# A feed-forward prologue in 28 streamed steps of 512 tokens, with products in three rounded parts

### What does this kernel compute?

```python
xn = _layernorm(x)                                   # 1024 x 512
x + attn(xn) + ffn(xn)

# ffn
inter = xf @ c1_w.T @ c2_w.T                         # 512 -> 16 -> 1792
blk = inter.reshape(B * T, 56, 32)
idx = argmax(blk, axis=-1) + arange(0, 1792, 32)     # one unit in each block of 32
h = relu(einsum('bkm,bm->bk', w1[idx], xf))
out = einsum('bk,bkm->bm', h, w2t[idx])

# attn, the part whose sums stand in the prologue
dt = softplus(dt + dt_bias)
A_cumsum = cumsum(-exp(A_log) * dt)                  # within chunks
```

### Which lines change?

The layer now goes by 28 steps, each a block of 128 hidden units for 512 tokens (14 blocks for each half of the tokens). The weight blocks w1 and w2 of a step are streamed through three buffers of 256 KB, split into a rounded part (ScalarE) and a rest (GpSimd), and both products of a step are three F32R products of 512 columns for each former one. The inward product puts units on the partitions, so that the hidden units need no transpose; the mask is made with tokens on the partitions, in bf16, and transposed instead. The hidden units are split in two parts as well. The running sums of dt, their transposes and the tables stand between the steps (`steps_one`, `steps_two`, `CUM`, `PERM`), and some scratch writes are issued by ScalarE. The outward sums of a half stay in PSUM over its 14 steps.

```diff
-        w1s = sb(ctx, "w1s", [P, KT, INTER])
-        w2s = sb(ctx, "w2s", [P, FT, HID])
+        mask = sb(ctx, "mask", [P, 2, CH, P], BF16)
+        maskT = sb(ctx, "maskT", [P, 2, TH], BF16)
+        hm = sb(ctx, "hm", [P, 2, TH])
+        hmp = sb(ctx, "hmp", [P, 2, 2, TH], F32R)
+        wxp = sb(sets, "wxp", [P, 2, 2, KT, P], F32R)
...
+            for i in range(AHEAD, 2 * STEPS):                       # SyncE
+                sp.wait_ge(s_lo, i - AHEAD + 1)
+                sp.dma_start(wxs[:, i % AHEAD], source(i)).then_inc(d_f[i % AHEAD], 16)
...
+            def low(i):                                             # GpSimd
+                pool.wait_ge(s_hi, i + 1)
+                pool.tensor_tensor(wxp[:, i % 2, 1], wxs[:, i % AHEAD], wxp[:, i % 2, 0], ALU.subtract).then_inc(s_lo, 1)
+            def low_hidden(n):
+                pool.wait_ge(s_hh, n + 1)
+                if n >= 2:
+                    pool.wait_ge(s_o, n - 1)
+                pool.tensor_tensor(hmp[:, n % 2, 1], hm[:, n % 2], hmp[:, n % 2, 0], ALU.subtract).then_inc(s_hl, 1)
+            for n in range(STEPS):
+                low_hidden(n)
+                low(item2(n))
+                if n + 2 < STEPS:
+                    low(item1(n + 2))
...
+            def high(i):                                            # ScalarE
+                act.wait_ge(d_f[i % AHEAD], 16 * (i // AHEAD + 1))
+                if i == 2:
+                    act.wait_ge(s_in, 1)
+                elif i > 2 and i % 2:
+                    act.wait_ge(s_in, (i - 1) // 2 + 1)
+                elif i > 2:
+                    act.wait_ge(s_o, (i - 2) // 2)
+                act.activation(wxp[:, i % 2, 0], wxs[:, i % AHEAD], ACT.Copy).then_inc(s_hi, 1)
+            for n in range(STEPS):
+                high_hidden(n)
+                high(item2(n))
+                if n + 1 < STEPS:
+                    copy_mask(n + 1)
+                if n + 2 < STEPS:
+                    high(item1(n + 2))
...
+            for n in range(STEPS):                                  # VectorE
+                if n + 2 < STEPS:
+                    pick(n + 2)
+                if n + 1 < STEPS:
+                    hidden_units(n + 1)
+                steps_one(n)
+                steps_two(n)
+                if n == FT - 1:
+                    add_up(0)
+            add_up(1)
...
+            def inward(n):                                          # TensorE
+                half, i = n // FT, item1(n)
+                pe.wait_ge(s_lo, i + 1)
...
+                for kk in range(KT):
+                    for a, b in ((0, 0), (0, 1), (1, 0)):
+                        last = pe.matmul(halfbank(n), wxp[:, i % 2, a, kk, :], xnp[:, half, b, kk, :],
+                                         start=kk == 0 and a + b == 0, stop=kk == KT - 1 and a == 1)
+                last.then_inc(s_in, 1)
+            def outward(n):
+                half, f, i = n // FT, n % FT, item2(n)
+                pe.wait_ge(s_lo, i + 1)
+                pe.wait_ge(s_hl, n + 1)
...
+                for c in range(CH):
+                    for a, b in ((0, 0), (0, 1), (1, 0)):
+                        last = pe.matmul(total(half * CH + c), hmp[:, n % 2, a, c * P:(c + 1) * P], flat[b],
+                                         start=f == 0 and a + b == 0, stop=f == FT - 1 and a == 1)
+                last.then_inc(s_o, 1)
+            inward(0)
+            gate(1)
+            turn(0)
+            for n in range(STEPS):
+                if n + 2 < STEPS:
+                    gate(n + 2)
+                if n + 1 < STEPS:
+                    inward(n + 1)
+                    turn(n + 1)
+                if n == 0:
+                    pe.wait_ge(s_v, 2)
+                outward(n)
+                if CUM <= n < CUM + NT:
+                    cumulate(n)
+                if PERM <= n < PERM + NT:
+                    turn_sums(n)
```

More of the change, by code:

```diff
@@ L40 @@
 BLK = 32
-NB = INTER // BLK
 RANK = 16
 FT = INTER // P
-FN = INTER // 4
+NBT = P // BLK
+STEPS = 2 * FT
+CUM = 8
+PERM = 16
 TABS = 3
@@ L141, in prologue @@
         tot = sb(ctx, "tot", [P, NT, NH])
-        tabs = sb(ctx, "tabs", [P, G, TABS, CH, HG])
+        csT = sb(ctx, "csT", [P, NT, P])
+        csE = sb(ctx, "csE", [P, NT, P])
+        tabs = sb(ctx, "tabs", [P, HALVES, G, TABS, CH, HG])
         csb = sb(ctx, "csb", [P, PARTS, L], BF16)
         s_hid = [sem(f"p_hid{t}") for t in range(NT)]
-        s_w = {k: sem(f"p_w_{k}") for k in ("w1", "w2a", "w2b", "c", "dt")}
+        s_wc, s_wdt = sem("p_wc"), sem("p_wdt")
+        d_f = [sem(f"p_f{b}") for b in range(AHEAD)]
         s_spill = sem("p_spill")
         s_const = sem("p_const")
+        s_pool = sem("p_pool")
         s_bn = sem("p_bn")
@@ L189, in normed, with total, item1, item2 @@
             return (xnz if t < CH else xn1)[:, :, (t % CH) * P:(t % CH + 1) * P]
+        def total(t):
+            return banks[1 + t % CH // 2][:, (t % 2) * HID:(t % 2 + 1) * HID]
+        def item1(n):
+            return 2 * n - 1 if n else 0
+        def item2(n):
+            return 2 * n + 2 if n < STEPS - 1 else 2 * n + 1
+        def source(i):
+            if i == 0:
+                return w1[0]
+            n = STEPS - 1 if i == 2 * STEPS - 1 else (i + 1) // 2 if i % 2 else i // 2 - 1
+            return w1[n % FT] if i % 2 and i < 2 * STEPS - 1 else w2[n % FT]
+        def halfbank(n):
+            return inner[:, (n % 2) * TH:(n % 2 + 1) * TH]
         block = ctx.enter_context(nc.Block())
@@ L196, in _ @@
                 sp.dma_start(residual(t), hidden[t * P:(t + 1) * P, :]).then_inc(s_hid[t], 16)
[L197 to L207, removed]
+            sp.dma_start(c1s[:], c1).then_inc(s_wc, 16)
+            sp.dma_start(c2s[:], c2).then_inc(s_wc, 16)
+            for i in range(AHEAD):
+                sp.dma_start(wxs[:, i], source(i)).then_inc(d_f[i], 16)
+            sp.dma_start(wdts[:], wdt).then_inc(s_wdt, 16)
+            sp.dma_start(dtb[:], bc(dt_bias, 0, [P, NH])).then_inc(s_wdt, 16)
+            sp.dma_start(aneg[:], bc(a_log, 0, [P, NH])).then_inc(s_wdt, 16)
             sp.dma_start(cws[:].rearrange("p g t k -> p g (t k)"), cw).then_inc(d_const, 16)
@@ L213, in _ @@
                              ).then_inc(d_const, 16)
[L215 to L224, removed]
+            for i in range(AHEAD, 2 * STEPS):
+                sp.wait_ge(s_lo, i - AHEAD + 1)
+                sp.dma_start(wxs[:, i % AHEAD], source(i)).then_inc(d_f[i % AHEAD], 16)
+            for k in range(AHEAD):
+                last = max(i for i in range(2 * STEPS) if i % AHEAD == k)
+                sp.wait_ge(s_lo, last + 1)
+                sp.dma_start(wxs[:, k], wp[0, k]).then_inc(d_w[k], 16)
             sp.wait_ge(s_add, NT)
@@ L242, in _ @@
                       allow_small_or_imprecise_dtypes=True).then_inc(s_const, 1)
[L244 to L263, removed]
@@ L271, in _ @@
[L271 to L283, removed]
+            pool.wait_ge(s_const, 4)
@@ L289, in _ @@
             act.activation(rstd[:], mv[:, :, 1], ACT.Sqrt, bias=epsc[:, 0:1]).then_inc(s_std, 1)
[L290 to L294, removed]
-            for half in range(HALVES):
+            for half in range(HALVES):
+                for c in range(CH):
+                    t = half * CH + c
+                    act.wait_ge(s_xt, t + 1)
+                    act.activation(normed(t),
+                                   banks[t % 2][:, 0:HID].rearrange("p (k c) -> p k c", k=KT),
+                                   ACT.Copy).then_inc(s_xnT, 1)
@@ L330, in _ @@
-            tables(0)
-            for t in range(NT):
-                for n, b in enumerate((1, 0)):
-                    act.wait_ge(s_ht, 2 * t + n + 1)
-                    if t:
-                        act.wait_ge(s_o, t)
-                    act.activation(hmT[:, 7 * b:7 * b + 7, :],
-                                   banks[b][:, 0:7 * P].rearrange("p (f c) -> p f c", f=7),
-                                   ACT.Copy).then_inc(s_htc, 1)
-                if t == 0:
-                    tables(1)
+            copy_mask(0)
@@ L342, in _, with pick @@
         @block.vector
         def _(dve):
+            def pick(n):
+                half = n // FT
+                b = n % 2
+                inter = gates.rearrange("p (n e) -> p n e", e=BLK)
+                many = [P, CH * NBT, BLK]
+                dve.wait_ge(s_gate, n + 1)
+                dve.tensor_reduce(mx[:, 0, :], inter, AX.X, ALU.max).then_inc(s_m, 1)
+                dve.wait_ge(s_m, 4 * n + 1)
+                dve.tensor_tensor(sel[:], inter, bc(mx[:, 0, :], 2, many), ALU.is_equal).then_inc(s_m, 1)
+                dve.wait_ge(s_m, 4 * n + 2)
+                dve.tensor_tensor(sel[:], sel[:], bc(ramp[:], 1, many), ALU.mult).then_inc(s_m, 1)
+                dve.wait_ge(s_m, 4 * n + 3)
+                dve.tensor_reduce(mx[:, 1, :], sel[:], AX.X, ALU.max).then_inc(s_m, 1)
+                dve.wait_ge(s_m, 4 * n + 4)
+                if n >= 2:
```

(174 more changed lines are left out.)

313 lines of the change are left out of this document (171 added, 142 removed).

### What did one profiled run look like?

The page is one execution under the profiler, slowest core; times in us unless marked ns, Lnnn a source line. Parts: engine busy times, 40 slices in busy tenths (PEclk is TensorE's granted clock), DMA queues, the critical chain, the costliest instruction groups (busy, mean ns, idle before and its releaser), DMA issues.

```text
span 2092.9 us, 25895 instructions
## 1 busy us (share of the span) xinstructions
PE 2008.9 (96%) x9552; PEld 1342.4 (64%) x9552; DVE 1604.7 (77%) x2303; ACT 906.8 (43%) x1225; POOL 454.8 (22%) x382
## 2 busy tenths in 40 slices
PE   6699988999999999999999999999999999999987
PEld 3344446666666676767676666666666666666654
DVE  6545434687878787878787989898988889898976
ACT  3100004645454545454545445454545454545431
POOL 1400003222222222222222222222222222222210
PEclk9899999999999999999999999999999999999998
DMA  5100004223131414131413242222323232323210
GB/s 211 41 15 0 0 20 131 73 61 110 60 115 47 129 46 124 47 116 54 119 56 119 81 132 89 80 80 79 104 72 110 76 109 76 104 72 109 77 61 21
DMA packets 77356, 168.96 MB, mean 81 GB/s; under 512 B 13088, under 2 KB 19360, under 8 KB 76720
## 3 DMA queue, kind: packets, MB, share of 16 engines
q1 hardware_dynamic: 55792, 103.60, 16.2%
q10 hardware_dynamic: 21440, 63.71, 10.1%
HBM read 157.05 MB, written 10.22 MB: 80 GB/s over the span
## 4 chain that ended last, share of the span: by engine, by line
PE 63%; DVE 13%; issue 7%; ACT 1%; POOL 0%; DVEq 0%; POOLq 0%; ACTq 0%
PE bank L731 31%; PE bank L823 17%; DVE conv L1056 4%; PE bank L762 4%; DVE conv L1060 4%; PE bank L749 4%; PE bank L784 3%; PE bank L774 2%; PE bank L791 2%; ACT conv L910 1%; DVE xdec L1149 1%; DVE ya L1121 1%; DVE ys L1172 1%; DVE xdt L1146 1%; DVE M L1164 1%
## 5 line engine op out<-in xcount | busy, mean ns | idle before, releaser
L731 PE MATMUL bank<-xnp,wxp 128*128 128x512 f32 x3456 | 866.1, 403 | 22.4 <-DVE conv L1060 11.4
L731 PEld LDWEIGHTS bank<-xnp,wxp 128*128 128x128 f32 x3456 | 640.0, 189 | 183.0 <-POOL wxp L1016 31.1
L1016 POOL TENSOR_TENSOR wxp<-wxs,wxp 128x512 fp32r<-128x512 f32 x288 | 383.0, 1332 | 1158.4 <-ACT wxp L903 1158.4
L823 PE MATMUL bank<-wos,gT 128*128 128x512 f32 x1024 | 451.9, 594 | 2.6 <-DVE gT L1137 2.6
L1056 DVE SCALAR_TENSOR_TENSOR conv<-bank,cws,conv 128x509 f32<-128x509 f32 (+2 forms) x480 | 358.0, 746 | 21.9 <-ACT conv L910 10.5
L823 PEld LDWEIGHTS bank<-wos,gT 128*128 128x128 f32 x1024 | 190.4, 191 | 218.0 <-issue 215.1
L910 ACT ACTIVATE conv<-bank,cbs,cws 128x512 f32<-128x512 f32 x160 | 124.2, 776 | 304.8 <-PE bank L731 304.8
L903 ACT ACTIVATE wxp<-wxs 128x512 fp32r<-128x512 f32 x288 | 179.1, 622 | 20.8 <-PEq L719 17.4
L1164 DVE SCALAR_TENSOR_TENSOR M<-M,gb 128x1024 f32<-128x1024 f32 x128 | 169.9, 1328 | 7.5 <-DVE gb L1156 0.5
L918 ACT ACTIVATE gT<-bank 128x512 f32<-128x512 f32 x128 | 76.3, 596 | 196.6 <-PE bank L731 195.9
L934 ACT ACTIVATE xT<-conv 128x512 f32<-128x512 f32 x160 | 100.0, 625 | 113.2 <-DVE conv L1060 85.0
(11 more groups left out here) (131 smaller groups left out, 1971.9 us busy)
## 6 DMA issues: line engine op xcount, KB each, us to landing
wxs<-wp SPq DMA_DIRECT2D x288, 256.0 KB, 2.7
wos<-wout ACTq DMA_DIRECT2D x64, 512.0 KB, 5.8
ecs<-ecs_scratch ACTq DMA_DIRECT2D x112, 256.0 KB, 4.1
state_scratch<-S SPq DMA_DIRECT2D x8, 512.0 KB, 2.9
S<-state_scratch SPq DMA_DIRECT2D x8, 512.0 KB, 3.8
w1s<-w SPq DMA_DIRECT2D x1, 3584.0 KB, 14.2
w2s<-w SPq DMA_DIRECT2D x2, 1792.0 KB, 20.1
out<-acc SPq DMA_DIRECT2D x8, 256.0 KB, 3.2
```

The costliest lines, as they stand in the source:

```text
L731: last = pe.matmul(bank(k), wxp[:, k % 2, a, kk, :], xnp[:, half, b, kk, :], start=kk == 0 and a + b == 0, stop=kk == KT - 1 and a == 1)
L823: last = pe.matmul(Y[:, 512:512 + HID], gT[u % 2][:, t, tokens(q)], wos[:, t, :], start=t == 0, stop=t == XT - 1)
L1016: pool.tensor_tensor(wxp[:, k % 2, 1], wxs[:, k % AHEAD], wxp[:, k % 2, 0], ALU.subtract).then_inc(w_lo, 1)
```

### How fast was the old version?

| what | value |
|---|---|
| median of 3 runs | 2098.9 us |
| profiled execution, its own time | 2094.91 us |
| its span | 2092.9 us |
| busy in the span: TensorE, VectorE, ScalarE, GpSimd | 96%, 77%, 43%, 22% |
| last outward product of the prologue ends | 308.3 us |
| first product of the scan starts | 317.5 us |
| 20 to 40 us: TensorE busy, granted clock | 16.69 us, 1.00 |
| 40 to 60 us | 17.31 us, 1.00 |
| 60 to 80 us | 5.73 us, 0.59 |
| 80 to 120 us | 39.18 us, 0.95 |
| 120 to 160 us | 39.54 us, 1.00 |
| VectorE, one mask operation or reduction over 448 elements in fp32 | 0.62 us |
| VectorE, the same over 1792 elements | 2.0 to 2.2 us |
| VectorE, hidden units times mask, 896 elements | 1.09 us |
| ScalarE, rounded part of a weight block, 512 elements | 0.62 us |

### What happened to the run time?

Run time went down by 1.6%.

The changed kernel takes 2064.99 us, the median of 4 runs (2063.74 to 2068.35), beside 2098.61 us for the kernel before (2095.41 to 2099.51). The ratio is 0.9841 with a 95% interval of 0.9827 to 0.9856, so the gain is 33.6 us. The profiled execution has a span of 2062.3 us, 30.6 us under that of before.

The account below looks back on a forecast made before the run. TensorE was taken to bound the feed-forward prologue: 42 + 28 x 7.0 + 8 for sums' products + 8 for stalls, about 254 us against 308.3. With 2 us for final additions, about 51 us gained: 2048 us, range 2036 to 2065.

Parts of the forecast that it names:

- The forecast's own terms: Prologue end moves from 308.3 to about 254 us, four final additions cost 2 us more; gain given as about 51 us.
- TensorE bounds the prologue, and its work per step times 28 sets the time: Feed-forward prologue: TensorE's step of 7.0 us (5.8 products, 0.9 gates, 0.3 transposes) times 28, plus what stands ahead and behind.
- Removing the hole between 60 and 80 us brings time: Prologue: the stretch where sums were computed, TensorE busy 5.7 of 20 us at granted clock 0.59, is removed.
- The stalls: Between steps: hand-overs have one to three us of slack, so only steps with extra sums stall, 5 to 12 us total.
- the sums' own products: TensorE's products for the sums, put at 8 us in the prologue's total.
- an average step: Engines behind TensorE fit under a 7.0 us step: GpSimd 4.0 us, VectorE about 3.8, ScalarE about 2.5.
- The 28 steps with their start: Prologue: steps start at about 42 us, as transposes, c1 and wdt products stay, then take 28 x 7.0 us.
- the gap: Between last outward product and scan: the four final additions now come together, 2 us more.
- The strongest way to the other side: Chain ScalarE rounding, GpSimd subtraction, TensorE, with two wxp slots, sets a 10 us step: 84 us more, kernel 2132 us.

### Why was the prediction right in direction and too large?

The forecast was 2048 us, 51 us faster; measured were 2065.0 us and 33.6 us. The stretch from 0 to the last outward product was forecast at 254 us and took 276.15 us. (The forecast's own terms, 308.3 less 254 less 2 us, give 52.3 us rather than 51.)

**What brought the gain.** The main cause is the new order of the work: TensorE hardly stands still any more. With the steps in the new order but all products in fp32 the kernel already took 2072.7 us, 26.3 us under the kernel before. In the stretch from the first inward to the last outward product, TensorE's idle time fell from 20.5 to 1.2 us, and its busy time from 249.6 to 241.7 us. The three rounded products added only about 8 us to that gain (2072.7 to 2065.0; 6.3 us by the end of the last outward product).

**TensorE bounds the prologue, and its work per step times 28 sets the time.** Right for the work, not for the waits. A step without waits took 7.17 us where 7.0 were forecast: 5.89 us for its two groups of rounded products (5.8 forecast), 1.08 for the gates (0.9) and 0.20 for the transposes of the mask (0.3). For the same steps with one fp32 product in place of three rounded ones, TensorE was busy for 241.7 of 242.9 us.

**Removing the hole between 60 and 80 us brings time.** Right, but the hole was not what the forecast took it for. It put it down to the running sums, and gave it no price of its own. Of the 20.5 us of idle time before, about 4 us lay around the sums and 13.2 us behind them, where TensorE waited for VectorE to make the mask and hidden units of the first tile of tokens. With the gates two steps ahead, in smaller pieces, a wait of 1.2 us at the first step is what is left of it. This is read from the traces; no run moved only the sums, or only the gates.

**Where the rounded products' gain went.** They made 26.2 us less of TensorE's busy time, and waits gave 19.7 us of it back. Rounded products need two parts of every operand, made by ScalarE and GpSimd, which is 4 us of GpSimd's time in a step of 7.2 us.

**The stalls, put at 5 to 12 us in all with 8 in the sum.** This is the step that failed: they took about 30 us. From the first gate of the steps (45.39 us) to the end of the last outward product are 230.8 us; 195.1 us of it are steps (28 x 7.17, less the 5.6 us that the last ones lack), 5.4 us are the sums' own products, and the rest, 30.2 us, are stalls. The waits on record are 19.5 us, and five product groups behind waits or at the start ran 1.4 to 1.6 us longer each, 7.6 us, at a granted clock that fell as low as 0.50 (238.6 to 240.9 us). Most of the last 3 us is 0.2 us at each of the 11 waits, as an outward product without a wait starts 0.2 us before the transposes ahead of it end.

The forecast looked at an average step, in which GpSimd (4.0 of 7.0 us), VectorE (3.8) and ScalarE (2.5) fit; measured were 4.1, 4.7 and 2.5 us, and those still fit. What it did not do is place the extra work in their queues, and its range for the stalls came from no row. GpSimd works its queue in order, so 5.5 us of subtraction for the second half of the tokens in step 0, and 19 us of mask building for the scan in steps 1 to 6, stood ahead of the part that the next outward product needed. VectorE's 6.5 us reciprocal made the hidden units late in the same way, and ScalarE's table load and exponentials did so in a late step. With GpSimd's extra work put ahead of the steps the kernel took 2056.7 us; with seven of the operations on dt narrowed to an eighth, which leaves out most of that part of the sums, 2059.5 us; with both, 2051.8 us. So 13.2 us of the 17 us between forecast and result lay in that side work. The same count gives stalls of about 16 us in that last kernel, still twice the 8 us of the sum: 7.7 us of waits, nearly all in the late steps and the last one, and about 6 us of slower product and gate groups.

**The slow clock behind a wait.** The forecast had no term for it. It is 7.6 us of the stalls.

**The other terms.** The 28 steps with their start were 42 + 196 us and came to 45.4 + 195.1 us, 2.5 us more. The steps started later, since their first gates waited 1.2 us for VectorE and the c1 products ran partly at the lower clock (5.30 instead of 3.60 us, granted clock 0.68). The sums' own products were put at 8 us and took 5.4 us, 2.6 us less. So these cancel, and the 22 us by which the stretch was longer are the stalls. The kernel missed by 17 us only, because the medians differ by 3.0 us more than the two profiled executions do, the rest being the 1.3 us of the forecast's sum and 0.5 us at the gap: from the last outward product to the scan it grew by 1.5 us, where 2 were forecast. The scan kept its time, as forecast.

**The strongest way to the other side,** a step of 10 us set by the chain from ScalarE over GpSimd to TensorE, did not come. It did come in small: in the last step, which has no inward product to cover the chain, every variant with rounded products waited 1.8 us, and in the late steps, where a copy of the sums ties ScalarE to the previous outward product, the slack was near nothing. Spreading the late extra work over more steps gained only 1.1 us (2051.8 to 2050.7 us, with runs that overlap).

What stays open: why the clock fell after some waits and not after longer ones, and what the late steps would gain if ScalarE rounded the hidden units before it copied the sums. No run tried either. Nor did a run give the kernel before its first tile's gates earlier and leave the rest, which would show how much of the gain needs the new steps at all.

### What carries over to other kernels?

When a product is split into cheap parts, price the making of the parts on the queue that makes them, step by step with all the side work that stands between, and not as an average share: here 26 us of saved product time became 6 to 8. Side work of an in-order engine belongs where that engine is idle; GpSimd was idle for 16.7 us ahead of its first weight block and for 21.7 us ahead of its first part of the hidden units. A short wait costs more than its length when the matrix engine's clock falls behind it: the step with the 3.5 us wait was 5.3 us longer than one without. And look at what a hole waits for before giving it a name: the one in the kernel before stood next to the sums, and 13.2 us of it were the first tile's mask.

### What did the runs show of the hardware?

Twelve F32R products (rounded operands, three for each former product) of 512 columns took 12 x 0.243 = 2.9 us, and the four fp32 products in their place 3.54 us, a ratio of 0.82. So three rounded products save less than a fifth over one in fp32.

VectorE and GpSimd hold each other up. VectorE's multiplication of two tensors in SBUF (L429) took 0.69 us alone and 2.39 us when it met GpSimd's 5.54 us subtraction; it ended at 59.91 us, 0.56 us after that one. GpSimd's subtraction took 4.53 us for the first half and 5.54 us for the second, where it started 1.13 us before the end of a VectorE operation that reads SBUF twice; put ahead of the steps, where it met none, the second took 4.50 us. The VectorE operation with one input in PSUM (L427) kept its 0.69 us beside it:

```profile
56.79 0.69 DVE L427 TENSOR_TENSOR sel<-bank,mx 128x512 f32<-128x512 f32 x1
57.52 2.39 DVE L429 TENSOR_TENSOR sel<-sel,ramp 128x512 f32<-128x512 f32 x1
59.94 0.69 DVE L431 TENSOR_REDUCE mx<-sel 128x16 f32<-128x512 f32 x1
```

Trainium skill, "SBUF — State Buffer", section "Who interferes with whom", says that a VectorE instruction with two SBUF inputs contends with a GpSimd instruction that reads SBUF, calls the port pair that they share an exclusive lock, and says that issue order decides who blocks. The trace agrees: the multiplication, issued second, took the 2.39 us above and ended after the subtraction.

The granted clock fell after waits of 3.5 us (to 0.56), 2.25 and 1.8 us (product groups of 4.48 and 4.46 us), but not after others of 2.67 and 2.78 us, whose groups took 3.06 and 3.07 us. Nor is it the same each time: behind the 1.8 us wait of the last step the group took 4.61 us in the changed kernel and in one variant, and 3.06 or 3.07 us in four others. The Trainium skill, "TensorE: Matmul & The Clock Gate", section "What's actually happening", names 1.2 GHz as the clock of an idle array and 2.4 GHz as that of a busy one; the trace agrees, with granted clocks of 1.00 and, from 238.6 to 240.9 us, 0.50 of 2.4 GHz.
